# Side operations of VectorE set ahead of the weighted product, other steps for the side work, and two loops written out

**Profile.** One profiled execution on the slowest core, in us unless ns is written; L12 is line 12 of the kernel. 1 busy time (PEld: TensorE's weight loads), 2 busy tenths in 40 slices (PEclk: granted clock), 3 DMA queues, 4 the chain that ended last, 5 costly groups with the idle time before them and its releaser, 6 DMA issues.

```text
span 1504.3 us, 27335 instructions
## 1 busy us (share of the span) xinstructions
PE 1145.0 (76%) x8964; PEld 669.9 (45%) x8965; DVE 1003.9 (67%) x2407; ACT 668.8 (44%) x1095; POOL 712.0 (47%) x778
## 2 busy tenths in 40 slices
PE   3009983899999986119973998889888988899998
PEld 2007661466666653017651444444444444344443
DVE  6605435788888874505436787778777776888876
ACT  2303330355555553203321655554555555556655
POOL 5652344133333334543345655555555554556665
PEclk9999995899999995559995999999999999999999
DMA  9244002000000000230004543343324433355553
GB/s 215 92 137 83 27 27 60 1 2 0 0 0 0 0 2 0 81 102 21 23 29 109 128 118 79 79 114 92 86 62 104 100 90 83 92 127 123 133 126 97
DMA packets 84918, 106.90 MB, mean 71 GB/s; under 512 B 9806, under 2 KB 48464, under 8 KB 84188
## 3 DMA queue, kind: packets, MB, share of 16 engines
q1 hardware_dynamic: 80220, 96.27, 26.2%
q0 software_dynamic: 4608, 9.48, 1.9%
HBM read 87.82 MB, written 17.90 MB: 70 GB/s over the span
## 4 chain that ended last, share of the span: by engine, by line
PE 40%; issue 24%; POOL 17%; DVE 11%; ACT 4%; DMA 3%; POOLq 1%; SPq 0%; DVEq 0%; ACTq 0%
POOL R L1728 5%; POOL sorted_x L528 5%; POOL R L1082 3%; DVE PS L1172 2%; PE PS L633 2%; PE PS L820 2%; PE PS L840 2%; PE PS L821 2%; PE PS L822 2%; PE PS L841 2%; PE PS L842 2%; PE PS L830 2%; PE PS L832 2%; PE PS L831 2%; PE PS L621 2%
## 5 line engine op out<-in xcount | busy, mean ns | idle before, releaser
L1172 DVE SCALAR_TENSOR_TENSOR PS<-PS,R 128x512 f32<-128x512 f32 x256 | 177.5, 693 | 141.3 <-POOL R L1082 138.3
L1082 POOL TENSOR_TENSOR R<-R,stage_b 128x512 f32<-128x512 f32 x128 | 162.1, 1270 | 174.4 <-ACT R L994 89.9
L994 ACT ACTIVATE R<-PS 128x512 f32<-128x512 f32 x256 | 153.0, 598 | 145.8 <-PE PS L822 138.4
L1082 POOL TENSOR_TENSOR R<-R,V 128x512 f32<-128x512 f32 x128 | 162.6, 1270 | 115.3 <-ACT R L994 78.6
L1001 ACT ACTIVATE R<-PS 128x512 f16<-128x512 f32 x256 | 152.2, 594 | 114.5 <-DVE PS L1172 113.5
L1165 DVE TENSOR_TENSOR R<-PS,R 128x512 f16<-128x512 f32 x256 | 174.0, 680 | 2.2 <-ACT R L1001 1.3
L550 POOL DMA_INDIRECT tokens_y<-R,target x80 | 81.1, 1014 | 141.2 <-ACT R L703 122.2
L1546 ACT ACTIVATE R<-PS 128x768 f32<-128x768 f32 x128 | 103.5, 808 | 53.2 <-PE PS L1429 51.4
L1725 POOL TENSOR_TENSOR carrier<-minus_half 128x1 f32<-128x1 f32 x128 | 25.7, 200 | 210.2 <-ACT R L1546 210.2
L840 PE MATMUL PS<-R,wd_hi 128*128 128x512 f16 x256 | 100.5, 393 | 16.6 <-DVE R L1165 16.6
L606 PE MATMUL PS<-ident,R 128*128 128x128 f16 x80 | 16.7, 243 | 120.4 <-DMA R<-sorted_x 117.4
(11 more groups left out here) (285 smaller groups left out, 3119.0 us busy)
## 6 DMA issues: line engine op xcount, KB each, us to landing
stage_b<-route_w SPq DMA_DIRECT2D x128, 256.0 KB, 4.3
V<-route_w SPq DMA_DIRECT2D x128, 256.0 KB, 4.7
sorted_x<-zeros SPq DMA_DIRECT2D x20, 258.0 KB, 9.2
R<-sorted_x SPq DMA_DIRECT2D x10, 516.0 KB, 6.8
R<-in_w SPq DMA_DIRECT2D x2, 2048.0 KB, 9.4
R<-tokens_y SPq DMA_DIRECT2D x8, 512.0 KB, 6.1
X<-in_x SPq DMA_DIRECT2D x4, 512.0 KB, 4.9
out<-X SPq DMA_DIRECT2D x8, 256.0 KB, 2.3
```

The source lines that it names most:

```text
L994: act.activation(gate[:, k % 2, :], PS[:, k % 2, :], ACT.Silu, scale=INV_A).then_inc(S("f1_act"), 1)
L1082: g.tensor_tensor(t1[:, k % 2, :], gate[:, k % 2, :], wb[slot // 2][:, slot % 2, k % 2, :], ALU.mult)\
L1172: v.scalar_tensor_tensor(PS[:, 2 + k % 4, :], PS[:, 2 + k % 4, :], INV_A, t1[:, k % 2, :], ALU.mult, ALU.mult)\
```

**Timings so far.**

| | before |
|---|---|
| median of three runs | 1507.12 us (1503.70 to 1508.82) |
| the profiled execution's own time | 1506.54 us |
| its span | 1504.3 us |
| PE busy, whole span | 1145.0 us (76%) |
| DVE busy, whole span | 1003.9 us (67%) |
| ACT busy, whole span | 668.8 us (44%) |
| POOL busy, whole span | 712.0 us (47%) |

**Reference program.**

```python
x = x + 0.5 * _L0_ffn_ref(_layernorm(x), ...)    # argmax over 8 experts, erf gelu, width 512
x = x + _L0_attn_ref(_layernorm(x), ...)         # causal softmax attention, 16 heads of 8
x = x + 0.5 * _L0_ffn_ref(_layernorm(x), ...)
x = x + 0.5 * _L1_ffn_ref(_layernorm(x), ...)    # router softmax, top 6 of 40; 32 gated experts of width 64
x = x + _L1_attn_ref(_layernorm(x), ...)         # linear attention with decay, no softmax
x = x + 0.5 * _L1_ffn_ref(_layernorm(x), ...)
```

```python
gate, up = jnp.split(x @ Wgu.T, 2, axis=-1)
y = jax.nn.silu(gate) * up @ Wd.T
out = out + we[:, None] * y
```

**Patch.** On DVE the side work of a step now stands between `low` and `weighted`. The transpose and the router's logits of the next block move to the front of the chain through `MISC`, the linear attention's transpose goes behind them, and the exponentials move from step 7 to step 5 or 6. `la_add`, its statistics and the start of the layer norm move up one step, `norm` to the end of the block before, `la_norm` from the end of the block before to step 1. The loops of the eight-expert stage (5 pairs of groups) and of the attention (16 sequences) are written out; with it, TensorE waits for the sorted rows of one pair of groups at a time.

```diff
-            for p in range(2):
-                body(p, p, p == 0, True, False, once * n * pairs or None)
-            with eng.Fori(1, pairs - 1) as j:
-                for p in range(2):
-                    body(j * 2 + p, p, False, True, False, (j + n * pairs) * once)
-            for p in range(2):
-                body(GROUPS_T - 2 + p, p, False, False, p == 1, once * (n * pairs + pairs - 1))
+            for g in range(GROUPS_T):
+                body(g, g % 2, g == 0, g + 2 < GROUPS_T, g + 1 == GROUPS_T, once * (n * pairs + g // 2) or None)
...
                     if k == 1 and ahead:
-                        if first:
-                            rows_back(1)
-                        elif isinstance(g, int):
-                            rows_back(*range(2, GROUPS_T // 2))
+                        rows_back((g + 2) // 2)
                         turn(g + 2)
...
-                if k == LA_TURN and c is not None:
+                if k == TURN and more:
                     pe.wait_ge(S("f1_wT"), m + 1)
-                    if c:
-                        pe.wait_ge(S("la_x"), c)
-                    la_turn(c)
-                if k == TURN and more:
-                    if c is not None:
-                        pe.wait_ge(S("la_xT"), c + 1)
-                    else:
-                        pe.wait_ge(S("f1_wT"), m + 1)
-                        if la_of(m - 1) is not None:
-                            pe.wait_ge(S("la_x"), la_of(m - 1) + 1)
+                    if la_of(m - 1) is not None:
+                        pe.wait_ge(S("la_x"), la_of(m - 1) + 1)
                     turn(m + 1)
                 if k == LOGITS and more:
                     logits(m + 1)
+                if k == LA_TURN and c is not None:
+                    pe.wait_ge(S("f1_lg"), m + 2)
+                    la_turn(c)
                 if k == LA_KEYS and c is not None:
-                    pe.wait_ge(S("f1_lg"), m + 2)
                     la_keys(c)
...
-                if k == EXP_AT:
+                if k == exp_at(m):
                     if more:
                         exp_scores(m + 1)
...
-                if k == NORM_AT and more:
-                    norm(m + 1)
                 if before is not None:
+                    if k == 0:
+                        la_add(before)
                     if k == 1:
-                        la_add(before)
-                    if k == 2:
                         v.wait_ge(S("la_x"), before + 1)
                         link(v, tile_stats(v, before * CHUNK_T, CHUNK_T))
-                    if k == 3:
+                    if k == 2:
                         tail_ln_dve(v, "ff1", before)
+                if k == LA_NORM_AT and c is not None:
+                    la_norm(c)
                 if k == TURN + 3 and more:
                     low_features(m + 1)
                 if k == LOGITS + 2 and more:
                     shifted(m + 1)
-                if k == EXP_AT + 1:
+                if k == exp_at(m) and more:
+                    scores(m + 1)
+                if k == exp_at(m) + 1:
                     if c is not None:
                         la_keys(c)
-                if k == EXP_AT and more:
-                    scores(m + 1)
-                if k == EXP_AT + 1 and more:
-                    choose(m + 1)
-                if k == EXP_AT + 4 and more:
+                    if more:
+                        choose(m + 1)
+                if k == exp_at(m) + 4 and more:
                     shares(m + 1)
+                if k == NORM_AT and m + 2 < BLOCKS:
+                    norm(m + 2)
...
-                if k == U1 - 1 and la_of(m + 1) is not None:
-                    la_norm(la_of(m + 1))
...
+                side(m, k)
                 weighted(m, k)
-                side(m, k)
...
+            norm(1)
...
-        LA_TURN, TURN, LOGITS, LA_KEYS, BY_TOKEN, LA_QUERIES, LA_VALUES, WEIGHTS, LA_SCORES, LA_MIX, LA_OUTPUT = \
-            0, 1, 3, 4, 7, 8, 9, 10, 11, 13, 14
-        EXP_AT, NORM_AT = 7, 0
+        TURN, LOGITS, LA_TURN, LA_KEYS, BY_TOKEN, LA_QUERIES, LA_VALUES, WEIGHTS, LA_SCORES, LA_MIX, LA_OUTPUT = \
+            0, 2, 3, 4, 7, 8, 9, 10, 11, 13, 14
+        LA_NORM_AT, NORM_AT = 1, 14
+
+        def exp_at(m):
+
+            return 5 if la_of(m) is None else 6
...
-            step(0, 0, True, False, False)
-            step(1, 1, True, True, False)
-            with eng.Fori(1, BATCH // 2 - 1) as j:
-                step(j * 2, 0, True, True, True)
-                step(j * 2 + 1, 1, True, True, True)
-            step(BATCH - 2, 0, True, True, True)
-            step(BATCH - 1, 1, False, True, True)
+            for b in range(BATCH):
+                step(b, b % 2, b + 1 < BATCH, b >= 1, b >= 2)
             finish(BATCH - 1, 1)
...
-            with g.Fori(0, BATCH) as b:
+            for b in range(BATCH):
```

More of the change, by code:

```diff
@@ L671, in body @@
                         up(1 - p, k, e_next[k])
-                    if k == 0 and not (isinstance(g, int) and g < 2):
+                    if k == 0 and g + n * GROUPS_T >= 2:
                         pe.wait_ge(S("f0_y"), g + n * GROUPS_T - 1)
                     if k == 1 and ahead:
-                        if first:
-                            rows_back(1)
-                        elif isinstance(g, int):
-                            rows_back(*range(2, GROUPS_T // 2))
+                        rows_back((g + 2) // 2)
                         turn(g + 2)
```

**Estimate beforehand.** The prediction took TensorE to bound the tail, busy 606 of 680 us. Its terms, 29 + 16 + 9 + 4 - 12 = 46 us saved, gave 1461 us, range 1438 to 1492.

**After the run.** New time over old: 0.9435, so faster.

| | before | after |
|---|---|---|
| median of four runs | 1507.14 us | 1420.93 us (1420.52 to 1425.6) |
| ratio | | 0.9435 (95% interval 0.942 to 0.9449) |
| profiled execution: span | 1504.3 us | 1419.1 us |
| start of the tail (first gate matmul) | 806.3 us | 788.8 us |
| tail, from there to the end | 698.0 us | 630.3 us |

The kernel became 86 us faster, nearly twice the 46 us of the forecast, and left the range on the fast side. Of the 85.2 us between the two spans, 67.7 us lie in the tail and 17.5 us ahead of it.

A forecast was written before the change was run, and what follows sets the result against it.

The forecast's parts named there:

- its waits for DVE's side work: In the tail, 74 us without TensorE work, mostly such waits: 29.1 us at the sums' transpose, 18.1 logits, 16.6 down product.
- Side work fills DVE's waits for POOL: In the tail, side work was to fill part of the 138 us in which DVE waits for POOL.
- 29 us of idle time: TensorE's wait for the keys at the transpose of the sums; nearly all 29 us should go.
- 16 us of clock: Half-clock matmuls after the keys' wait: about ten cost 2 us a block, 16 us over eight blocks.
- 9 us won at the logits: Low features ahead of their product: 0.7 us at each of 14 waits and some POOL delay, 9 of 18 us.
- 12 us given back: Loss for ACT's remaining exponentials hole, DVE work delaying the weighted product, and a tighter chain from logits to keys: 12 us.
- 26 us net: Tail idle time: 29 us at the keys and 9 us at the low features, less 12 us given back.
- 4 us over all stages: Written-out loops in the two expert stages and attention, where TensorE is busy 272 of 308 us: some 4 us gained.

**Why the prediction was wrong, and what it had right.**

**The main cause** of the 86 us is the order of two lines on DVE. With the side work ahead of the weighted product and nothing else changed the kernel took 1434.39 us against 1510.2 us, ratio 0.9493. Before, the weighted product waited for POOL in 149 of its steps (138.3 us in the tail), and the side operation behind it waited with it although its operand was ready: in the block looked at, the exponential of the keys ended at 1154.68 us and the keys' operation ran at 1159.18 us. The side work goes through one PSUM bank, link by link, and several links are matmuls in TensorE's own order, so a late link stops the main matmuls too.

The Trainium skill, page "PSUM — Partial Sum Buffer", section "Engine vs sequencer instructions", says that VectorE's queue is strictly first in, first out and that TensorE's matmuls start in program order. The trace agrees: the keys started only after the product ahead of them (1158.57 us), and TensorE stood 3.64 us at the transpose until 1159.98 us, and the next gate product started only behind it, at 1160.89 us.

**Right: where the kernel is bound, and the direction.** The forecast named TensorE in the tail and its waits for DVE's side work. The transpose's 29.1 us are gone. Side work fills DVE's waits for POOL: 138.3 us became 54.0 us.

**Wrong: one late operation priced apart from its chain.** The forecast put 45 us on the linear attention's keys (29 us of idle time, 16 us of clock) and about nothing on all other side work (9 us won at the logits, 12 us given back). With all side work ahead but the keys the kernel took 1465.34 us against 1509.72 us, so the rest brings 44 us. The keys on top of it bring 31 us (1434.39 us). The keys alone bring nothing: 1516.74 us, since a 29.3 us wait appeared at the next link, the addition of the sums. The same operation is worth nothing in one surrounding and 31 us in the other. The forecast's term for the keys' wait came out only because the change moves every link; that was luck.

**Wrong: the idle time won in the tail.** The forecast made it 26 us net; TensorE's idle time fell by 41.2 us. The logits' wait went almost whole, from 18.1 to 1.4 us, where 9 us were forecast; the forecast's own working, 0.7 us at each of 14 waits, is 9.8 us before any of POOL's delay. Waits that had no term went as well: 5.0 us at the linear attention's transpose and 3.8 us at the transpose of a block's rows. The 12 us given back did come, as a sum: the down products wait 21.4 us where it was 16.6 us, the gate products 9.9 us where it was 2.6 us. But the new order is not what costs most of it. With the order alone the down products wait 7.4 us, less than before, and the gate products 4.5 us. Of the 21.4 us in the full change 13.2 us are waits for ACT's copy of a block's sums, which comes late behind the normalising of 2.89 us that the change put into step 1 of a linear-attention block. That is read from the trace of one block; no run moved this piece alone.

**Wrong: the clock.** The forecast took 16 us for matmuls at half clock behind the keys' wait, ten in each of eight blocks, and nothing behind any other wait. The tail's 2998 matmuls were busy 614.7 us at a mean granted clock of 0.95 before and 588.2 us at 0.99 after: 26.5 us. The term at the keys was too large: TensorE was busy 602.8 us with all side work ahead but the keys and 589.8 us with the keys too, 13.0 us. The forecast had read the worst block, in which nine matmuls of 512 columns took 0.6 instead of 0.38 us; in the other seven it was four to six. The term that it left out is larger than its error there: the other side work, put ahead, took 12.0 us off TensorE's busy time (614.7 to 602.8 us).

**Wrong: the written-out loops.** The forecast gave them 4 us over all stages, with no row behind it. With the loops alone written out the kernel took 1494.54 us against 1510.2 us, and with the expert loop written out on TensorE alone 1492.8 us. Six groups of the first expert stage went from 68.97 to 60.43 us, about 1.4 us a group, the second stage gained the same, and the attention within 1.5 us nothing. So the cost lies in TensorE's own instruction stream, not on the other engines. About 0.6 us of the 1.4 us are eight transposes with the product behind them (1.08 against 0.44 us in the group looked at), and about 0.3 us are idle time at a group's first up product (0.8 to 1.3 us in the loop, 0.7 us written out). The first group of a pass took 0.5 to 0.9 us more than the second (11.83 against 11.00 us in the last pass). How the rest splits between register work, addresses and the loop's end wasn't tried. The Trainium skill, page "Advanced Engine Details and Errata", section "Control Flow Timing", puts a compare-and-branch at about 108 ns; an estimate by that page, one such branch for each of three passes in two stages, is 0.65 us. The measured 16 to 17 us are far above it, so by that price the branch itself is a small part.

Together: 15 us too little in idle time, 10.5 us in clock and 13.5 us in loops make the 39 us between the forecast's 46 us and the 85.2 us of the spans.

**What the moved steps do.** Alone they bring nothing: 1508.04 us against 1510.2 us, ratio 0.9991, since the down products took the time over (16.6 to 40.1 us). With the order changed they seem to cost 6 us: the tail takes 624.5 us with the order alone and 630.3 us in the full change, one trace each, and the times agree with that (1510.2 us at the full change's ratio of 0.9435 is 1424.9 us; 1434.39 us less the loops' 15.7 us is 1418.7 us). A block with linear attention takes 41.3 us with the order alone and 41.9 us in the full change, one without it 34.5 and 33.8 us. So the old steps with the new order and written-out loops might be faster still; that kernel wasn't run.

**What to carry to other kernels.**

Where an in-order engine does both a product that waits for another engine and side operations whose operands are ready, put the side operations into that wait; see first that they are links of a chain that the bounding engine walks in its own order. Keep long ones out of a step whose product something on the bounding engine's path needs soon: by the trace one of 2.89 us cost 1.64 us of TensorE's time in a block here. Price such a chain as a whole: freeing one link moved the wait to the next one, 29.1 us to 29.3 us. And price a sequencer loop on the bounding engine from the trace, by the time of one group inside the loop against one outside it (11.0 to 11.9 us against 10.2 us here).

**What the runs showed of the hardware.**

The loop's cost was not seen on ACT, DVE and POOL: those three in loops or in straight code made no difference (1492.8 and 1494.54 us with overlapping intervals), while the same loop on TensorE cost 8.5 us a stage. In the attention, 16 sequences long, the loops of all engines cost at most 1.5 us.

The granted clock moves with the idle time of TensorE enough to matter in a sum: in the tail 83.3 us of idle time went with 0.95, 42.1 us with 0.99. What a microsecond less of idle time takes off the busy time is no fixed number, though: 26.5 us for 41.2 us in the full change (0.64), 24.9 us for 48.6 us with the order alone (0.51), 12.0 us for 32.3 us with all side work ahead but the keys (0.37).
